# One core, selective scan, attention and experts in float32: q and k projected once per pair of heads, the half-head exchange of the rotary embedding made by DMA, keys prepared ahead of queries

## The chip, the core and the metric

The kernel runs on one core of a Trainium2 chip. A core has TensorE (PE, the matmuls; PEld is its weight load), VectorE (DVE), ScalarE (ACT), GpSimd (POOL) and SyncE (SP), which here only issues DMAs. The engines run apart from each other and wait on semaphores. The metric is the device time of one launch in microseconds. About 0.2% is what a measurement of this kernel can tell.

## The reference

Four sequences of 1024 tokens with 128 features go through a selective scan layer and then through attention with experts. The change touches the attention only, 16 heads of 64 features:

```python
q = (xn @ q_w + q_b).reshape(b, s, H, HD).transpose(0, 2, 1, 3)
k = (xn @ k_w + k_b).reshape(b, s, H, HD).transpose(0, 2, 1, 3)
v = (xn @ v_w + v_b).reshape(b, s, H, HD).transpose(0, 2, 1, 3)
q = _rope(q, theta)
k = _rope(k, theta)
scores = jnp.where(causal, jnp.einsum("bhqd,bhkd->bhqk", q, k) * scale, -jnp.inf)
ctx = jnp.einsum("bhqk,bhkd->bhqd", jax.nn.softmax(scores, axis=-1), v)
# _rope: x1, x2 = x[..., 0::2], x[..., 1::2]
# concatenate([x1 * cos - x2 * sin, x1 * sin + x2 * cos], axis=-1)
```

## The kernel before

A batch is one sequence. Each batch passes three stages with a barrier of all engines between them (`part_end`): the scan, the attention, the experts. The attention goes by pairs of heads, eight per batch. q and k of a pair lie transposed: 128 partitions (two heads of 64 features), 1024 tokens along the free dimension. Matrix products in full precision are made in parts: every operand is split into a rounded high part and the remainder, and `parts_product` (lines 1178 to 1182) makes three matmuls of 512 columns of them.

**Rotary embedding.** Within a head the even features lie in the lower 32 partitions and the odd ones in the upper 32. The embedding needs x times cosine plus the exchanged x (upper and lower 32 partitions swapped) times a signed sine. The kernel projects q and k twice: with the weights, and with a copy of the weights whose features are exchanged already (`w_pair` has four blocks: q, q exchanged, k, k exchanged). So there are eight projections per pair, numbered 0 to 7: for each half of 512 tokens, one for the cosine and one for the sine, q first. VectorE adds the bias to each and multiplies by the table (`turned_of`, L978) into `turned`, GpSimd adds the two products into `roped` (L538, in `prepare`).

**From roped to operands.** ScalarE rounds q and k of each head (`high`, L688) into `q_split` and `k_high`, VectorE makes the low part of q (`low`, L993), GpSimd copies k_high for the other half of the partitions (L441) and makes `k_low` (L550). Only then can the scores of the pair be made (L1320, L1321).

**Order.** The program of every engine is written out by hand, for each pair a `step` of 16 slots `t`. Slot `t` belongs to the unit of 128 queries `t // 2` and head `t % 2`, whose row of keys grows from 128 to 1024. TensorE in slot t: perhaps a projection for the next pair, pieces of the weighted values (L1341), the values of the next pair (L1305, slots 9 and 10), the output projection (L1356), then the transposes of the probabilities of unit t-1 (L1330), then the scores of unit t+2. These scores use the banks that the exponentials of unit t (L695 on ScalarE) have read, and wait for them. VectorE takes the projections, finds the smallest score of unit t+2 (L1003, or L1008 and L1010) and makes `low` in slots 7 and 8. ScalarE makes the exponentials of unit t, `high` for the next pair in slots 5 and 6 (q) and 9 and 10 (k), and copies the transposes out (L707). GpSimd's `prepare` for the next pair goes four additions, then `widen` (the inverses of this pair), then the copies of k_high and k_low; last `split_pair` splits the weights for the pair after. SyncE loads the weights of a pair two ahead (`load_pair`, L408).

Pair 0 of each batch is prepared in a prologue before the first step, with four banks for the projections; its step has no older pair to finish, and the last step (pair 7) has no next pair to prepare. The six steady steps between them are a loop of three turns of two steps. `x_at` counts how many results have passed through the bank X (7) and its partner 3, and gives each its place.

Of the kernel before, what the change touches and what calls it, by code (L numbers as in the profile page):

```python
# [7 lines left out]
ALU = mybir.AluOpType  # L8
ACT = mybir.ActivationFunctionType
# [84 lines left out]
X_ALL = 14 * PAIRS  # L94
X_PAIR = 14
# [8 lines left out]
LOW_AT = {7: 0, 8: 1}  # L104
# [8 lines left out]
def proj_bank(k):  # L113
    return 3 if k in (1, 3, 5) else 7


def x_at(p, kind, k, first, last):

    base = X_PAIR * p + 8
    if kind == "proj":  # L120
        return base + k + (2 if first else 0)
    if kind == "old":
        return base + (k if last else (8, 11)[k])
    if kind == "vals":
        return base + k + (10 if first else 9)
    return base + k + (2 if last else 12)


def program(nc, ins, out):
    with ExitStack() as ctx:  # L130
# [88 lines left out]
        w_pair_high = [sb(f"w_pair_high{i}", [P, 4, P], F32R, a_ctx) for i in range(2)]  # L219
        w_pair_low = [sb(f"w_pair_low{i}", [P, 4, P], F32R, a_ctx) for i in range(2)]  # L220
        w_pair = [sb(f"w_pair{i}", [P, 4, P], F32, a_ctx) for i in range(2)]
# [85 lines left out]
        x_out, x_taken = sem("x_out"), sem("x_taken")  # L307
        roped_ready, high_a, high_p = sem("roped_ready"), sem("high_a"), sem("high_p")
# [47 lines left out]
        GATE_BANK = 6  # L356

# [33 lines left out]
        def _(sp):  # L391
# [10 lines left out]
            with sp.Fori(0, BATCH) as b:  # L402
# [4 lines left out]
                def load_pair(pair, buf):  # L407
                    sp.dma_start(w_pair[buf][:, :, :], ins["w_pairs"][bass.ds(pair, 1), :, :, :].rearrange(  # L408
# [3 lines left out]
                load_pair(1, 1)  # L412
                with sp.Fori(0, PAIRS // 2 - 1) as r:
                    for k in range(2):

                        sp.wait_ge(w_pair_split, SPLITS * b + 2 * r + k + 1)
                        sp.sem_inc(passed, 1)
                        load_pair(2 * r + 2 + k, k)
                sp.wait_ge(w_pair_split, SPLITS * b + PAIRS - 1)
                sp.sem_inc(passed, 1)  # L420
                load_pair(PAIRS, 0)
# [24 lines left out]
        def _(pool):  # L446
# [27 lines left out]
            with pool.Fori(0, BATCH) as b:  # L474
# [1088 lines left out]
```

## Time and profile before

| | |
|---|---|
| median of 3 runs | 2507.6 us (2507.32 to 2508.99) |
| the profiled execution | 2507.55 us |
| its span, first to last instruction | 2505.6 us |
| mean granted clock of TensorE | 0.916 |
| busy: TensorE, weight loads, VectorE, ScalarE, GpSimd | 82%, 54%, 67%, 57%, 37% of the span |
| chain that ended last, by engine | PE 59%, DVE 20%, issue 10%, ACT 5%, POOL 4% |

The attention of the first batch takes from about 157 to 510 us of the trace: prologue to 183, first step to 217, steps of 40 us, the last one from 458. Busy shares of such a stage are averages; the timelines of one step say which wait ends last. A row of a timeline gives the start, the duration and, in brackets, how long the engine had been idle and what released it.

### The profile page before, as it was taken

How to read it: one execution, taken by the hardware profiler on the slowest of the kernel's cores; microseconds unless marked ns; L12 is line 12 of the kernel's file. 1: busy time of each engine (PE TensorE's matmuls, PEld its weight loads, DVE VectorE, ACT ScalarE, POOL GpSimd, SP SyncE). 2: the span in 40 equal slices, each digit the busy share in tenths (PEclk: the TensorE clock that was granted, in tenths of full speed). 3: DMA queues.
4: the chain of work that ended last, by engine and by line, in shares of the span. 5: the costliest groups of instructions: out<-in, count | busy, mean ns of one | idle time of the engine just before them, and what ended most of it. 6: DMA issues, size and time to landing. Idle time of an engine off the chain costs nothing.

```text
span 2505.6 us, 41253 instructions
## 1 busy us (share of the span) xinstructions
PE 2063.1 (82%) x10326; PEld 1363.4 (54%) x10326; DVE 1666.8 (67%) x2947; ACT 1440.3 (57%) x2785; POOL 920.0 (37%) x797
## 2 busy tenths in 40 slices
PE   3749999879675999987966699996996669999698
PEld 1236666547324666655732466664662256666466
DVE  3957676669485666647948666674794766666488
ACT  2517676647542766655744366674674346766366
POOL 1544343223164434313315444341332453434222
PEclk9879999979796999997979799999897979999899
DMA  2000000001000000001100000000110000000011
GB/s 60 0 26 5 9 8 0 1 28 40 10 0 26 10 5 8 0 1 34 34 10 0 26 10 5 8 0 9 30 30 10 13 14 8 9 4 0 11 34 32
DMA packets 36210, 35.48 MB, mean 14 GB/s; under 512 B 3992, under 2 KB 30976, under 8 KB 36096
## 3 DMA queue, kind: packets, MB, share of 16 engines
q1 hardware_dynamic: 36096, 34.14, 4.7%
q8 instruction: 50, 0.82, 0.1%
q14 instruction: 64, 0.52, 0.1%
HBM read 32.03 MB, written 2.10 MB: 14 GB/s over the span
## 4 chain that ended last, share of the span: by engine, by line
PE 59%; DVE 20%; issue 10%; ACT 5%; POOL 4%; DVEq 1%; ACTq 0%; DMA 0%; POOLq 0%; SPq 0%
PE ps L1341 10%; PE ps L1180 7%; PE ps L1181 7%; PE ps L1182 7%; PE ps L1330 6%; DVE state L930 6%; PE ps L1320 4%; PE ps L1321 4%; PE ps L1356 3%; PE ps L1448 2%; PE ps L1208 2%; DVE q_split L993 2%; PE ps L1172 2%; DVE bx L923 2%; DVE ps L1008 1%
## 5 line engine op out<-in xcount | busy, mean ns | idle before, releaser
L707 ACT ACTIVATE probsT<-ps 128x512 f32<-128x512 f32 (+3 forms) x768 | 349.6, 493 | 382.4 <-PE ps L1330 381.7
L695 ACT ACTIVATE probs<-ps,least 128x640 f32<-128x640 f32 (+7 forms) x512 | 380.6, 743 | 65.4 <-DVE least L1003 59.5
L1330 PE MATMUL ps<-ident,probs 128*128 128x128 f32 x2304 | 349.4, 279 | 10.4 <-ACT probsT L707 10.2
L1320 PE MATMUL ps<-k_high,q_split 128*128 128x512 f32 (+3 forms) x768 | 309.2, 403 | 57.8 <-POOL k_low L550 38.6
L1330 PEld LDWEIGHTS ps<-ident,probs 128*128 128x128 f32 x2304 | 262.9, 141 | 128.2 <-issue 91.6
L538 POOL TENSOR_TENSOR roped<-turned 128x512 f32<-128x512 f32 x128 | 192.6, 1506 | 286.1 <-DVE turned L978 274.2
L1341 PE MATMUL ps<-probsT,vals 128*64 128x512 f32 (+3 forms) x1536 | 290.4, 502 | 5.2 <-ACT probsT L707 5.2
L1003 DVE CUSTOM_DVE_ANT_0 ps<-ps,row_masks 128x128 f32<-128x128 f32 (+3 forms) x256 | 127.6, 499 | 235.2 <-PE ps L1321 232.5
L1010 DVE TENSOR_REDUCE least<-ps 128x1 f32<-128x640 f32 (+3 forms) x256 | 262.3, 1025 | 9.1
L1321 PE MATMUL ps<-k_low,q_split 128*128 128x512 f32 (+3 forms) x768 | 259.0, 349 | 0.0
L755 ACT ACTIVATE hid<-ps,cols 128x512 f32<-128x512 f32 x256 | 176.4, 689 | 105.2 <-PE ps L1182 77.1
L1138 DVE TENSOR_TENSOR hg_low<-hg,hg_high 128x512 fp32r<-128x512 f32 x256 | 232.4, 908 | 0.7 <-ACT hg_high L763 0.7
L492 POOL TENSOR_TENSOR cs<-state,c_rows 128x1024 f32<-128x1024 f32 x64 | 150.8, 2356 | 175.6 <-DVE state L930 175.6
L441 POOL TENSOR_SCALAR inverse_wide<-inverse 128x512 f32<-128x512 f32 x64 | 39.7, 621 | 465.8 <-DVE inverse L1014 465.8
L1133 DVE TENSOR_TENSOR hg<-hid,ps 128x512 f32<-128x512 f32 x256 | 174.6, 682 | 52.7 <-ACT hid L755 34.7
L1320 PEld LDWEIGHTS ps<-k_high,q_split 128*128 128x128 f32 x768 | 149.0, 194 | 104.3 <-ACT probs L695 51.3
L1008 DVE TENSOR_TENSOR ps<-ps,row_masks 128x128 f32<-128x128 f32 x256 | 75.1, 294 | 151.2 <-PE ps L1321 148.2
L1341 PEld LDWEIGHTS ps<-probsT,vals 128*64 128x64 f32 x1536 | 95.3, 137 | 146.2 <-issue 129.6
L441 POOL TENSOR_SCALAR w_high<-w 128x256 fp32r<-128x256 f32 x128 | 56.8, 443 | 289.1 <-PE ps L1182 286.6
L763 ACT ACTIVATE hg_high<-hg 128x512 fp32r<-128x512 f32 x256 | 159.5, 623 | 1.9 <-PE ps L1182 1.4
L550 POOL TENSOR_TENSOR k_low<-roped,k_high 64x1024 fp32r<-64x1024 f32 x64 | 154.2, 2409 | 11.5 <-POOL k_high L441 6.5
L1321 PEld LDWEIGHTS ps<-k_low,q_split 128*128 128x128 f32 x768 | 149.0, 194 | 11.5
(213 smaller groups left out, 4252.2 us busy)
## 6 DMA issues: line engine op xcount, KB each, us to landing
w<-in_w SPq DMA_DIRECT2D x128, 128.0 KB, 2.0
w_pair<-in_w_pairs SPq DMA_DIRECT2D x36, 256.0 KB, 2.7
xin<-in_x SPq DMA_DIRECT2D x5, 512.0 KB, 3.9
out<-acc SPq DMA_DIRECT2D x4, 512.0 KB, 4.1
pos<-in_c_pos SPq DMA_DIRECT2D x1, 512.0 KB, 5.5
v_w<-in_v_w SPq DMA_DIRECT2D x1, 512.0 KB
o_w<-in_o_w SPq DMA_DIRECT2D x1, 512.0 KB
v_b<-in_v_b SPq DMA_DIRECT2D x1, 512.0 KB
```

Source lines behind the costliest of these rows:

```text
L538: pool.tensor_tensor(roped[:, k, c * HALF:(c + 1) * HALF], turned[:, 0, g % 2, :], turned[:, 1, g % 2, :], ALU.add).then_inc(roped_ready, 1)
L695: act.activation(probs[:, t % 2, 0:width(t)], banks(2 * (t % 2))[:, 0:width(t)], ACT.Exp, bias=least[:, t:t + 1], scale=-1.0, accum_out=ro ...
L707: act.activation(dst, ps[:, T_BANK + g % 2, 0:k1 - k0], ACT.Copy).then_inc(t_taken, 1)
L755: act.activation(hid[:, c, :], ps[:, c, :], ACT.Gelu, bias=cols[:, bass.ds(C_B1 + e, 1)]).then_inc(hid_ready, 1)
L1010: dve.tensor_reduce(least[:, t:t + 1], scores, AX_X, ALU.min).then_inc(least_ready, 1)
L1138: dve.tensor_tensor(hg_low[:, buf, :], hg[:, buf, :], hg_high[:, buf, :].bitcast(F32), ALU.subtract).then_inc(hg_low_ready, 1)
L1180: pe.matmul(o, w_high, x_high, start=first, stop=False, skip_group_check=True)
L1181: pe.matmul(o, w_high, x_low, start=False, stop=False, skip_group_check=True)
L1320: pe.matmul(o, q, k_high[par][h][:, k0:k1], start=True, stop=False)
L1321: made = pe.matmul(o, q, k_low[par][h][:, k0:k1], start=False, stop=True)
L1330: made = pe.transpose(ps[:, T_BANK + g % 2, at - k0:at - k0 + P], probs[:, t % 2, at:at + P], ident[:, :])
L1341: made = pe.matmul(ps[HD * g:HD * (g + 1), CTX_BANK, at:HALF].rearrange("p (i q) -> p i q", q=P), vals[par][:, j, g, :], probsT[c][:, g, p ...
```

## The change

- q and k are projected once: `w_pair` holds two blocks (every second one of the array in memory), and a pair has four projections instead of eight: k's two halves first, then q's. They stand in slots 0, 2, 4 and 6 and use bank X alone.
- VectorE multiplies each projection by the cosine and by the sine table; the sign of the sine table is turned, since the product is now signed before the exchange.
- SyncE exchanges the sine product: `swap` issues four DMAs of 32 partitions by 512 elements per half, from `turned` into `roped`, 16 per pair. Before each it waits until the half is in `turned` and, before the first of k and of q, until the previous pair's operands have been made from `roped`.
- GpSimd waits for the four DMAs and adds the cosine product into `roped` in place. It adds k's halves, makes k's copies and low parts, and then adds q's halves; `widen` follows at the end.
- ScalarE rounds k in slots 5 and 6 and q in 9 and 10. VectorE's `low` of q moves from slots 7 and 8 to 11 and 12.

```diff
-X_PAIR = 14
+X_PAIR = 10
+PROLOGUE_X = 6
+PROJ_AT = (0, 2, 4, 6)
-LOW_AT = {7: 0, 8: 1}
+LOW_AT = {11: 0, 12: 1}
...
+                def swap(p, x_of):
+                    n = b * PAIRS + p
+                    for g in range(4):
+                        j, c = divmod(g, 2)
+                        if c == 0:
+                            sp.wait_ge(high_a, 4 * n + 2 + 2 * j)
+                            sp.sem_inc(passed, 1)
+                            sp.wait_ge((low_p, low_d)[j], 2 * n + 2)
+                            sp.sem_inc(passed, 1)
+                            sp.wait_ge(high_p, 2 * n + 2)
+                            sp.sem_inc(passed, 1)
+                        sp.wait_ge(x_taken, X_ALL * b + x_of(g) + 1)
+                        sp.sem_inc(passed, 1)
+                        for to in range(0, P, QUARTER):
+                            at = to ^ QUARTER
+                            sp.dma_start(roped[to:to + QUARTER, j, c * HALF:(c + 1) * HALF],
+                                         turned[at:at + QUARTER, 1, g % 2, :]).then_inc(swapped[g % 2], 16)
+                def step(p, buf, first):
+                    sp.wait_ge(w_pair_split, SPLITS * b + p + 1)
+                    sp.sem_inc(passed, 1)
+                    load_pair(p + 2, buf)
+                    swap(p + 1, lambda g: x_at(p, "proj", g, first, False))
...
                 def prepare(p, par, x_of, between):
-                    for g in range(4):
-                        k, c = divmod(g, 2)
-                        pool.wait_ge(x_taken, X_ALL * b + x_of(2 * g + 1) + 1)
-                        pool.wait_ge(high_a, 4 * n + 2 + 2 * k)
-                        pool.wait_ge((low_d, low_p)[k], 2 * n + 2)
-                        pool.wait_ge(high_p, 2 * n + 2)
-                        pool.tensor_tensor(roped[:, k, c * HALF:(c + 1) * HALF], turned[:, 0, g % 2, :],
-                                           turned[:, 1, g % 2, :], ALU.add).then_inc(roped_ready, 1)
-                    between()
+                    def add(g):
+                        j, c = divmod(g, 2)
+                        pool.wait_ge(swapped[g % 2], DMA_ALL * (2 * n + g // 2 + 1))
+                        part = roped[:, j, c * HALF:(c + 1) * HALF]
+                        pool.sem_inc(passed, 1)
+                        pool.tensor_tensor(part, turned[:, 0, g % 2, :], part, ALU.add).then_inc(roped_ready, 1)
+                    add(0)
+                    add(1)
...
+                    add(2)
+                    add(3)
+                    between()
...
+                    for i, table in enumerate((cos_t, sin_t)):
+                        made = dve.scalar_tensor_tensor(turned[:, i, g % 2, :], ps[:, bank, :],
+                                                        cols[:, bass.ds(C_QK + 4 * s + 2 * (1 - j), 1)], table[:, sl],
+                                                        ALU.add, ALU.mult)
+                    made.then_inc(x_taken, 1)
```

GpSimd, a steady step's `prepare`, before, from the third addition on (`roped<-turned` is an addition, `inverse_wide` is widen):

```order
L538 TENSOR_TENSOR roped<-turned 128x512
L533 ISA
L538 TENSOR_TENSOR roped<-turned 128x512
L519 ISA
L521 ISA
L441 TENSOR_SCALAR inverse_wide<-inverse 128x512
L526 REGISTER_ALU
L541 REGISTER_ALU
L441 TENSOR_SCALAR k_high<-roped 64x1024
L546 REGISTER_ALU
L441 TENSOR_SCALAR k_high<-roped 64x1024
L546 REGISTER_ALU
```

The same place now, from the additions of k to those of q:

```order
L560 TENSOR_TENSOR roped<-turned,roped 128x512 x2
L564 ISA
L465 TENSOR_SCALAR k_high<-roped 64x1024
L569 REGISTER_ALU
L465 TENSOR_SCALAR k_high<-roped 64x1024
L569 REGISTER_ALU
L572 REGISTER_ALU
L573 TENSOR_TENSOR k_low<-roped,k_high 64x1024
L572 REGISTER_ALU
L573 TENSOR_TENSOR k_low<-roped,k_high 64x1024
L557 ISA
L560 TENSOR_TENSOR roped<-turned,roped 128x512 x2
```

The additions of q, which stood ahead of the copies, now stand behind both k_low.

SyncE, the steady loop (two steps), before:

```order
L408 ISA
L408 DMA w_pair<-in_w_pairs 128x512
L416 REGISTER_ALU
L408 ISA
L408 DMA w_pair<-in_w_pairs 128x512
L413 REGISTER_ALU
L413 COMPARE_AND_BRANCH
```

One step of it now:

```order
L409 DMA w_pair<-in_w_pairs 128x2x128
L421 ISA
L423 ISA
L427 ISA
L431 DMA roped<-turned 32x512 x4
L427 ISA
L431 DMA roped<-turned 32x512 x4
L421 REGISTER_ALU
L427 ISA
L431 DMA roped<-turned 32x512 x4
L427 ISA
L431 DMA roped<-turned 32x512 x4
```

Sixteen transfers within the core's memory stand behind each load of weights. TensorE, slots 1 and 2 of a steady step, where projections 1 and 2 and a value product stand (before):

```order
L1321 MATMUL ps<-k_low,q_split 128x256
L1180 MATMUL ps<-xn_high,w_pair_high 128x512
L1181 MATMUL ps<-xn_low,w_pair_high 128x512
L1182 MATMUL ps<-xn_high,w_pair_low 128x512
L1336 REGISTER_ALU
L1337 ISA
L1341 MATMUL ps<-probsT,vals 64x512 x4
L1328 ISA
L1330 MATMUL ps<-ident,probs 128x128
L1316 REGISTER_ALU
```

And now:

```order
L1350 MATMUL ps<-k_low,q_split 128x256
L1365 REGISTER_ALU
L1366 ISA
L1370 MATMUL ps<-probsT,vals 64x512 x4
L1357 ISA
L1359 MATMUL ps<-ident,probs 128x128
L1345 REGISTER_ALU
L1349 MATMUL ps<-k_high,q_split 128x256
L1350 MATMUL ps<-k_low,q_split 128x256
L1324 ISA
L1209 MATMUL ps<-xn_high,w_pair_high 128x512
L1210 MATMUL ps<-xn_low,w_pair_high 128x512
```

The projection ahead of slot 1's value product is gone; the one behind it stays.

## Rows read from the trace of the kernel before

**Rows 1.** Busy time by stretch: us, PE, PEld, DVE, ACT, POOL, granted clock, DMA share, GB/s.

```profile
157.00:183.00 26.00, 12.51 (x53) 10.44 (x54) 13.07 (x15) 6.47 (x7) 20.13 (x13) 0.70 0.08 20
...
261.00:300.00 39.00, 36.68 (x228) 26.52 (x224) 25.26 (x47) 26.76 (x60) 16.12 (x12) 1.00 0.02 8
```

**Rows 2.** Groups by line and shape: count, busy us, mean ns, idle before.

```profile
L1180 PE MATMUL ps<-xn_high,w_pair_high 128*128 128x512 f32 x256 | 114.0, 445 | 17.2 <-DVE xn_low L971 15.0 <-issue 2.2
...
L1182 PE MATMUL ps<-xn_high,w_pair_low 128*128 128x512 f32 x256 | 106.6, 416 | 0.0
```

**Rows 3.** TensorE's timeline in one steady step: start us, us, engine, line, [idle before <-releaser].

```profile
257.11 0.46 PE L1180 MATMUL ps<-xn_high,w_pair_high 128*128 128x512 f32 x1
...
259.81 1.94 PE L1341 MATMUL ps<-probsT,vals 128*64 128x512 f32 x8
...
281.19 1.16 PE L1305 MATMUL ps<-v_w,xnT 128*128 x8 [1.12 <-DVE vals L984]
...
282.65 0.47 PE L1320 MATMUL ps<-k_high,q_split 128*128 128x512 f32 x1
...
297.59 0.49 PE L1180 MATMUL ps<-xn_high,w_pair_high 128*128 128x512 f32 x1 [0.27 <-issue]
```

**Rows 4.** ScalarE's timeline in the same step.

```profile
258.59 1.09 ACT L707 ACTIVATE probsT<-ps 128x512 f32<-128x512 f32 x2 [0.48 <-PE ps L1330]
...
278.53 1.06 ACT L688 ACTIVATE k_high<-roped 64x1024 fp32r<-64x1024 f32 x1
...
280.11 0.91 ACT L695 ACTIVATE probs<-ps,least 128x768 f32<-128x768 f32 x1
```

**Rows 5.** VectorE's timeline in the same step.

```profile
258.37 0.75 DVE L978 SCALAR_TENSOR_TENSOR turned<-ps,cols,cos_t 128x512 f32<-128x512 f32 x1 [0.40 <-PE ps L1182]
...
275.08 1.22 DVE L993 SCALAR_TENSOR_TENSOR q_split<-roped,q_split 64x1024 fp32r<-64x1024 f32 x1
```

**Rows 6.** GpSimd's timeline in the same step.

```profile
270.06 1.28 POOL L538 TENSOR_TENSOR roped<-turned 128x512 f32<-128x512 f32 x1 [3.71 <-DVE turned L978]
...
282.46 1.04 POOL L441 TENSOR_SCALAR k_high<-roped 64x1024 fp32r<-64x1024 f32 x1 [0.27 <-POOL inverse_wide L441]
...
284.90 2.37 POOL L550 TENSOR_TENSOR k_low<-roped,k_high 64x1024 fp32r<-64x1024 f32 x1 [0.16 <-POOL k_high L441]
```

**Rows 7.** DMA issues of the page: KB each, median us to landing.

```profile
w<-in_w SPq DMA_DIRECT2D x128, 128.0 KB, 2.0
w_pair<-in_w_pairs SPq DMA_DIRECT2D x36, 256.0 KB, 2.7
...
cols<-in_cols SPq DMA_DIRECT2D x1, 43.5 KB, 1.8
```

**Rows 8.** SyncE's timeline where a batch's experts begin: four issues in a row.

```profile
510.71 1.77 SPq L424 DMA_DIRECT2D w<-in_w  x4
```

**Rows 9.** The loads of w, view by tile: fastest, median and slowest landing.

```profile
DMA to landing us min/median/max: 1.9/2.0/3.0
```

**Rows 10.** TensorE's timeline at the first batch's attention prologue and first step.

```profile
162.80 0.79 PE L1180 MATMUL ps<-xn_high,w_pair_high 128*128 128x512 f32 x1 [3.73 <-DVE xn_low L971]
...
181.95 0.47 PE L1320 MATMUL ps<-k_high,q_split 128*128 128x128 f32 x1 [9.66 <-POOL k_low L550]
...
182.86 0.73 PE L1180 MATMUL ps<-xn_high,w_pair_high 128*128 128x512 f32 x1
```

**Rows 11.** VectorE's timeline, the same prologue.

```profile
164.61 0.75 DVE L978 SCALAR_TENSOR_TENSOR turned<-ps,cols,cos_t 128x512 f32<-128x512 f32 x1 [1.95 <-PE ps L1182]
```

**Rows 12.** GpSimd's timeline, the same prologue.

```profile
179.37 2.34 POOL L550 TENSOR_TENSOR k_low<-roped,k_high 64x1024 fp32r<-64x1024 f32 x1 [0.16 <-POOL k_low L550]
```

**Rows 13.** TensorE's timeline in the first step.

```profile
203.26 0.48 PE L1320 MATMUL ps<-k_high,q_split 128*128 128x512 f32 x1
```

**Rows 14.** TensorE's timeline in the first batch's last step.

```profile
466.06 0.44 PE L1330 MATMUL ps<-ident,probs 128*128 128x128 f32 x2
470.43 0.38 PE L1167 MATMUL ps<-partial,mean_of 128*128 128x2 f32 x2 [3.93 <-DVE partial L868]
```

More of the change, by code:

```diff
@@ L122, in x_at @@
     if kind == "old":
-        return base + (k if last else (8, 11)[k])
+        return base + (k if last else (4, 7)[k])
     if kind == "vals":
-        return base + k + (10 if first else 9)
-    return base + k + (2 if last else 12)
+        return base + k + (6 if first else 5)
+    return base + k + (2 if last else 8)
 def program(nc, ins, out):
@@ L307, in program @@
         x_out, x_taken = sem("x_out"), sem("x_taken")
+        swapped = [sem(f"swapped{i}") for i in range(2)]
         roped_ready, high_a, high_p = sem("roped_ready"), sem("high_a"), sem("high_p")
@@ L544, in prepare @@
                         pool.sem_inc(passed, 1)
-                        pool_copy(pool, k_high[par][h][other, :], roped[own, 1, :]).then_inc(high_p, 1)
+                        pool_copy(pool, k_high[par][h][other, :], roped[own, 0, :]).then_inc(high_p, 1)
                         pool.wait_ge(high_p, 2 * n + h + 1 + 2)
@@ L687, in high @@
                     act.wait_ge(roped_ready, 4 * n + 2 * k + 2 + 2)
-                    act.activation((q_split, k_high)[k][par][h][own, :], roped[own, k, :], ACT.Copy,
-                                   scale=(-SCALE, 1.0)[k]).then_inc(high_a, 1)
+                    act.activation((k_high, q_split)[k][par][h][own, :], roped[own, k, :], ACT.Copy,
+                                   scale=(1.0, -SCALE)[k]).then_inc(high_a, 1)
                 def exponentials(n, t):
@@ L1035, in step @@
                     for t in range(UNITS_A):
-                        if t < 8 and not last:
-                            turned_of(n + 1, p + 1, at("proj", t), t, proj_bank(t))
+                        if t in PROJ_AT and not last:
+                            g = PROJ_AT.index(t)
+                            turned_of(n + 1, p + 1, at("proj", g), g, X_BANK)
                         if t == SPREAD_AT[1] + 1 and not first:
@@ L1059, in step @@
                             smallest(n + 1, t + 2 - UNITS_A)
-                for k in range(8):
-                    turned_of(b * PAIRS, 0, k, k, PROLOGUE_BANK[k % 4])
+                for g in range(4):
+                    turned_of(b * PAIRS, 0, g, g, PROLOGUE_BANK[g])
                 for c in range(2):
-                    values(0, 0, 8 + c, c, PROLOGUE_BANK[(8 + c) % 4])
+                    values(0, 0, 4 + c, c, PROLOGUE_BANK[c])
                 for h in range(2):
@@ L1366, in step @@
                     for t in range(UNITS_A):
-                        if t < 8 and not last:
-                            if t == 0:
+                        if t in PROJ_AT and not last:
+                            g = PROJ_AT.index(t)
+                            if g == 0:
                                 pe.wait_ge(w_pair_split, SPLITS * b + p + 2)
-                            bank_free(at("proj", t) - (1 if 0 < t < 7 else 0))
-                            project(t, 1 - par, proj_bank(t))
+                            bank_free(at("proj", g))
+                            project(g, 1 - par, X_BANK)
                         if t == SPREAD_AT[1] and not first:
@@ L1402, in _ @@
                 pe.wait_ge(w_pair_split, SPLITS * b + 1)
-                for x in range(10):
-                    if x >= 4:
-                        bank_free(x - 3)
-                    if x < 8:
-                        project(x, 0, PROLOGUE_BANK[x % 4])
-                    else:
-                        values(0, x - 8, PROLOGUE_BANK[x % 4])
+                for g in range(4):
+                    project(g, 0, PROLOGUE_BANK[g])
+                for c in range(2):
+                    bank_free(c + 1)
+                    values(0, c, PROLOGUE_BANK[c])
                 for t in range(2):
```

53 lines of the change are left out of this document (23 added, 30 removed).

## The prediction, made before the changed kernel was run

> **What bounds the kernel now.** I read first the busy time by stretch: between 261 and 300 us, one steady step of the attention (one pair of heads), TensorE is busy 36.68 of 39 us at full clock and no other engine over 27 [rows 1]. So a step looks bound by TensorE, and the projections are a part of it: 24 matmuls of 512 columns per pair, of some 0.42 us each [rows 2]. Half of them go. The reader should next look at which waits a step contains, in the timelines of one step, 257.11 to 297.59, 40.5 us [rows 3]. A step has 16 slots (0 to 15). TensorE hardly waits up to slot 7; at slot 10 it idles 1.12 us for VectorE's vals, and the scores of slot 10 start at 282.65 [rows 3]. VectorE is behind there because its two q_split operations of 1.22 us stand in slots 7 and 8 [rows 5]. After slot 10 TensorE is nearly closed up to the next step. So whatever sets the scores of slot 10 sets the length of the step. Besides the steady steps (six per batch) there are, per batch, a prologue that prepares pair 0 with nothing beside it, a first step (pair 0) and a last one (pair 7), which projects nothing.
>
> **What is removed, and what stays in the way.** Twelve matmuls per pair go. At full clock they follow each other every 0.23 us (257.11, 257.41, and so on), so four products less are 2.8 us less of TensorE in a steady step. Not all of it shortens even the first half. The product of slot 1 sits before the first value product (L1341), which starts at 259.81 because it waits for ScalarE's copy of the last turned block, 258.59 plus 1.09 [rows 3, 4]: there the removed 0.7 us becomes idle time. The other three (slots 3, 5, 7) are worth 2.1 us, if nothing else is late. VectorE makes the same eight products; they only stand in four slots instead of eight. GpSimd's four additions (1.28 us each) stay, and its splitting of the weights halves, where it had time to spare.
>
> **What is added: the exchange by DMA.** Each half of q and k now needs, after its sine product, four DMAs of 64 KB from SyncE, and only then GpSimd's addition. No transfer inside SBUF is in the trace; the nearest rows are loads: 43.5 KB land in 1.8 us, 128 KB in 2.0, 256 KB in 2.7 [rows 7], and four issues in a row take 1.77 us, 0.44 each [rows 8]. I take 0.1 for SyncE's wait, 3 x 0.44 for the issues ahead of the last, 1.85 for the last to land (between the first two loads) and 0.1 for GpSimd's wait: **3.4 us** from VectorE's last product to the addition, where the trace has about 0.1. The bounds: 1.9 us if the four cost no more than one (1.8 and a wait); 4.5 if the last takes the 3.0 us of the slowest load of w [rows 9].
>
> The Trainium skill (DMA: Bandwidth & Descriptors, Rules for kernel authors) speaks against the cut: two transfers to disjoint parts of the partitions serialize on the same 16 engines, so one transfer should be used. Taken fully (four landings one behind another, 7.4 us) this would put 4 us more on each exchange. The trace does not agree: the four loads issued 0.44 apart each land in 1.9 to 3.0 us [rows 8, 9].
>
> **A steady step, followed through.** I use the clock of the step at 257.11. Product 0 is unchanged; VectorE starts its cosine at 258.37 and, with the sine right behind it, ends at 259.7 [rows 5]; the exchange ends at 263.1, the addition at 264.4. Product 1 (second half of k) now stands in slot 2 and starts as late as what stood there, at about 262.0, since slot 1 gained nothing. VectorE ends its pair of products at 264.6, the exchange ends at 268.0, the addition at **269.3**. ScalarE wants k for its rounded copy in slot 5, at about 268 once the first half is shorter, and gets it at 269.4; scores of slot 6 wait for ScalarE about 0.9 us, which takes back part of the 2.1.
>
> Behind 269.3 GpSimd has its chain in the new order: two copies of k_high (1.04 and 0.2 between), two k_low (2.37 and 0.16) [rows 6], and only then the two additions of q (1.28 and 0.2). That is 2.5 + 5.1 + 2.9 = 10.5 us: q is ready at **279.8**. The additions of q need nothing of k_low; they are merely queued behind it. ScalarE's copy of q stands in slot 9, where k_high stood, at 278.53; after it come the copies out of PSUM and the exponentials of slot 10, started at 280.11 and 0.91 long [rows 4], for which the scores of slot 10 (they reuse their banks) wait. Now: 279.8 + 1.05 + 0.65 + 0.91 = 282.4, so scores at 282.5 against 282.65. **The step gains about 0.1 us instead of 2.1.** The rest of the step is as before; the two q_split operations are now in slots 11 and 12, where VectorE waits 1.5 to 2.1 us for scores and hides them. If that cover were gone they would cost up to 1.2 each.
>
> Bounds of a steady step: with an exchange of 1.9 us q is there at 278.3 or before, other waits take over, and the gain is at most 1.4 us (ScalarE then reaches q at about 277.7). With 4.5 us the loss is 1.0.
>
> **The prologue.** Before: scores start at 181.95, after the last k_low, 179.37 plus 2.34 [rows 10, 12]. After: k's first half is turned from 164.61 [rows 11] to 166.0, its second half to 167.3. SyncE is still issuing for the first until 167.7, so the second lands at 170.8 and is added by 172.1. Then copies and k_low to 179.6 (5.1 + 2.5 again), the additions of q to 182.5, ScalarE's two copies of q (1.05 each) to 184.7 and VectorE's second q_split (1.22) to 186.1. Scores start at 186.3: **+4.3 us** per batch. The queries that come last now have three engines behind them.
>
> **The first step.** It has no older pair's work to cover anything. It starts at 182.86 [rows 10]. Product 1 can start when VectorE has emptied the one bank, at 186.0, at the low clock; turned by 189.2, exchanged by 192.6, added by 193.9; plus 10.5 gives q at 204.4. ScalarE's copy 1.05, copy out 0.65, exponentials 0.91: scores of slot 10 at 207.1 where the trace has 203.26 [rows 13]. **+3.9 us** per batch. The last step has no change.
>
> **Sum.** Per batch 4.3 + 3.9 - 6 x 0.1 = 7.6; four batches +30.4 us. The profiled execution took 2507.55 us (span 2505.6 and 1.95 around it), equal to the median 2507.6, so 2538 us. SyncE issues nothing else during these steps but one weight load, and all else is untouched.
>
> **The rivals.**
> (1) Faster: the exchange ends soon enough that q never is the last thing. It decides at an exchange of about 2.3 us. For it: a single small load lands in 1.8 [rows 7]. Against it: four issues alone cost 1.3 before the last one starts [rows 8]. At 1.9 us: prologue +2.8, first step +2.4, steady -1.4 each: 5.2 - 8.4 = -3.2 per batch, 2495 us. Chance 0.17.
> (2) No change: an exchange near 2.5 us, steady steps -0.9, prologue and first step +6.4 together: +1 per batch, 2511. Chance 0.08.
> (3) Slower than my forecast by the exchange: 4.5 us gives (5.4 + 5.0 + 6 x 1.0) x 4 = 66, 2573. Chance 0.15.
> (4) TensorE's clock falls at the new stall ahead of slot 10 (some 2 us of idle time in 3.7 us, from 278.9 to 282.5). In the last step the granted clock fell from 2.4 to 1.2 GHz when TensorE had waited 3.93 us, to 470.43 [rows 14]; at the present waits of 1.12 us the row of the steady step shows 1.00 [rows 1]. One spell costs about 2 us, as the matmuls after 182.86 stand 0.43 instead of 0.23 apart for some ten of them. In 24 steps: 48 us more, 2586. Chance 0.08, since the new stall is broken by value products.
> Forecast itself: 0.52.
>
> The Trainium skill (TensorE: Matmul & The Clock Gate, HAM oscillation) has idle gaps longer than a few microseconds throw the clock back; that is what would make (4), and the row at 470.43 agrees with it.
>
> **How the numbers follow.** A measurement of this kernel tells about 0.2% from no change. Slower by more: forecast, (3), (4), 0.75; same 0.08; faster 0.17. The range 2500 to 2578 takes in both ends of the exchange save their outermost microseconds, and most of (1).
>
> **What the profile after would show.** Right: 512 DMA issues of 64 KB (4 x 4 x 32) landing some 1.9 us after issue; GpSimd's third addition starting right behind k_low; ScalarE idle before its copy of q in slot 9, released by the addition; TensorE's busy time down by some 160 us (384 matmuls of 0.42) with the idle time before the scores and value matmuls up by more; prologue ending near 186, steady steps still 40.3 to 40.5 us. Wrong: if ScalarE's copy of q never waits in steady steps, or if steps are 39 us or shorter, it is rival (1); if landings stretch with four in flight, (3); if the granted clock in a steady step is under 1.00, (4).

## The result and the profile after

The changed kernel takes 2547.6 us (2537.85 to 2551.09, 4 runs) beside 2508.3 us for the kernel before on the same chip: ratio 1.0148, 95% interval 1.0117 to 1.0179, or +39.3 us. The profiled execution took 2551.09 us (span 2549.2 against 2505.6), so the trace has 43.6 us to explain. The page of the changed kernel: busy time by engine, the chain of work that ended last by engine, and the new DMA's count, size and landing.

```profile
PE 1996.8 (78%) x9942; PEld 1303.3 (51%) x9942; DVE 1650.7 (65%) x2947; ACT 1445.9 (57%) x2785; POOL 853.3 (33%) x797
...
PE 43%; DVE 16%; POOL 15%; issue 11%; ACT 7%; DMA 3%; SPq 3%; ACTq 1%; DVEq 1%; POOLq 0%
...
roped<-turned SPq DMA_DIRECT2D x512, 64.0 KB, 2.0
```

GpSimd (POOL), busy a third of the time, is 15% of the chain, and the DMA with SyncE's issuing 6%. One steady step of the changed kernel, from 267.70 to 310.72 us, answers to [rows 3 to 6]. It is the longest of the 24 (43.0 us, the mean is 40.70): its exchange of k's second half took 4.5 us, where 20 of the 24 steps have 4.05 to 4.12, and TensorE's clock falls in it. Those 20 steps show the same chain with shorter waits, and three rows of one of them follow below. First VectorE's last product of k and SyncE's four issues for it:

```profile
274.32 0.74 DVE L1005 SCALAR_TENSOR_TENSOR turned<-ps,cols,sin_t 128x512 f32<-128x512 f32 x1
275.15 2.41 SPq L431 DMA_DIRECT2D roped<-turned  x4
```

Then GpSimd's chain. Its second addition of k, k_high and k_low, and only behind them the two additions of q:

```profile
279.57 1.28 POOL L560 TENSOR_TENSOR roped<-turned,roped 128x512 f32<-128x512 f32 x1 [3.81 <-DMA roped<-turned]
...
281.36 1.04 POOL L465 TENSOR_SCALAR k_high<-roped 64x1024 fp32r<-64x1024 f32 x1 [0.51 <-POOL roped L560]
...
283.79 2.36 POOL L573 TENSOR_TENSOR k_low<-roped,k_high 64x1024 fp32r<-64x1024 f32 x1 [0.16 <-POOL k_high L465]
...
288.94 2.51 POOL L560 TENSOR_TENSOR roped<-turned,roped 128x512 f32<-128x512 f32 x2 [0.27 <-POOL k_low L573]
```

And what waits for it: ScalarE's copies of k and q, and TensorE at three places, the first of them where the removed product of slot 1 stood, idle as forecast.

```profile
280.88 1.06 ACT L714 ACTIVATE k_high<-roped 64x1024 fp32r<-64x1024 f32 x1 [2.28 <-POOL roped L560]
...
291.49 1.06 ACT L714 ACTIVATE q_split<-roped 64x1024 fp32r<-64x1024 f32 x1 [2.71 <-POOL roped L560]
```

```profile
270.40 1.94 PE L1370 MATMUL ps<-probsT,vals 128*64 128x512 f32 x8 [0.66 <-ACT probsT L733]
...
283.03 0.50 PE L1349 MATMUL ps<-k_high,q_split 128*128 128x512 f32 x1 [1.30 <-ACT probs L721]
...
293.08 0.77 PE L1359 MATMUL ps<-ident,probs 128*128 128x128 f32 x5 [1.41 <-ACT probsT L733]
```

The reader should see one chain in these three engines: product, exchange, GpSimd's queue, ScalarE's in-order queue, TensorE. The sine products of q end at 279.13 and 282.94 and their exchanges land 3.9 us later, at about 283.0 and 286.9; the additions start at 288.94, since they stand behind 5 us of k_low.

The same waits in the step behind it, from 310.72 to 350.98 us, one of the 20: ScalarE at k and at q, TensorE ahead of the transposes of slot 10.

```profile
323.47 1.06 ACT L714 ACTIVATE k_high<-roped 64x1024 fp32r<-64x1024 f32 x1 [1.82 <-POOL roped L560]
333.77 1.06 ACT L714 ACTIVATE q_split<-roped 64x1024 fp32r<-64x1024 f32 x1 [2.41 <-POOL roped L560]
```

```profile
335.36 0.77 PE L1359 MATMUL ps<-ident,probs 128*128 128x128 f32 x5 [1.10 <-ACT probsT L733]
```

To see where the 43.6 us are I took from both traces the time from a batch's first projection to its first scores (prologue), from there to GpSimd's second widening of the factors (first step), and from one such widening to the next. Means over the four batches:

| per batch, us | before | after | predicted | measured |
|---|---|---|---|---|
| prologue | 19.7 | 25.2 | +4.3 | +5.5 |
| first step | 39.5 | 43.7 | +3.9 | +4.3 |
| six steady steps | 6 x 40.26 | 6 x 40.70 | -0.6 | +2.7 |
| last step | 36.3 | 37.5 | 0 | +1.15 |
| start of the first projection | | | | -0.6 |

The five rows together, over four batches, are +52 us in the attention. The stages without any edit gave 8 back: the experts take 109.3 us instead of 110.8 in three of four batches, and one of the three stretches from there to the next attention 136.3 instead of 139.5. Experiments 7 and 8 have no exchange and get such gifts too.

### The profile page after: what moved, and what is told of

The parts are those of the page before. It is cut to its first block, busy times and chain, and to the rows that moved or that the text cites. A ratio compares the mean times of both kernels' runs of the same rounds, so it can differ in the third digit from the quotient of the medians.

```text
span 2549.2 us, 40901 instructions
## 1 busy us (share of the span) xinstructions
PE 1996.8 (78%) x9942; PEld 1303.3 (51%) x9942; DVE 1650.7 (65%) x2947; ACT 1445.9 (57%) x2785; POOL 853.3 (33%) x797
## 4 chain that ended last, share of the span: by engine, by line
PE 43%; DVE 16%; POOL 15%; issue 11%; ACT 7%; DMA 3%; SPq 3%; ACTq 1%; DVEq 1%; POOLq 0%
PE ps L1370 6%; POOL k_low L573 6%; PE ps L1209 5%; DVE state L956 5%; PE ps L1211 5%; PE ps L1210 5%; POOL roped L560 4%; PE ps L1359 4%; PE ps L1349 3%; PE ps L1385 3%; DMA roped<-turned 3%; POOL k_high L465 3%; SPq L431 3%; PE ps L1350 2%; PE ps L1476 2%
## 5 line engine op out<-in xcount | busy, mean ns | idle before, releaser
L1349 PE MATMUL ps<-k_high,q_split 128*128 128x512 f32 (+3 forms) x768 | 316.2, 412 | 136.3 <-DVE q_split L1021 75.3
L1359 PE MATMUL ps<-ident,probs 128*128 128x128 f32 x2304 | 355.7, 282 | 42.2 <-ACT probsT L733 42.0
L1350 PE MATMUL ps<-k_low,q_split 128*128 128x512 f32 (+3 forms) x768 | 264.8, 357 | 0.0
L560 POOL TENSOR_TENSOR roped<-turned,roped 128x512 f32<-128x512 f32 x128 | 161.5, 1273 | 242.9 <-DMA roped<-turned 234.3
```

What stands on the lines that cost most here:

```text
L560: pool.tensor_tensor(part, turned[:, 0, g % 2, :], part, ALU.add).then_inc(roped_ready, 1)
L1349: pe.matmul(o, q, k_high[par][h][:, k0:k1], start=True, stop=False)
L1350: made = pe.matmul(o, q, k_low[par][h][:, k0:k1], start=False, stop=True)
L1359: made = pe.transpose(ps[:, T_BANK + g % 2, at - k0:at - k0 + P], probs[:, t % 2, at:at + P], ident[:, :])
```

## Experiments

Times are ratios to runs of the kernel before on the same chip.

**1. The additions of q ahead of k_low.** Nothing but the place of two calls in GpSimd's program:

```diff
                     pool.wait_ge(high_p, 2 * n + h + 1 + 2)
+                add(2)
+                add(3)
                 for h in range(2):
                     ...k_low...
-                add(2)
-                add(3)
                 between()
```

> The changed kernel with one move on GpSimd: the two additions of q stand ahead of the two k_low, not behind them. Theory (the queue behind k_low makes q late): q is ready about 5 us earlier, ScalarE no longer waits at its copy of q in slot 9, steady steps go from 40.1 and 40.9 us to about 39.4, the first step and the prologue end about 2 us earlier each. That is 24 x 1.1 + 4 x 4 = 42 us less: about 2505 us. Rival (the exchange of k, which ScalarE awaits in slot 5, or the clock sets the step, and the queue on GpSimd only fills the wait): at most 10 us less, 2538 us or more.

Measured: 2496.11 us, ratio 0.9945 (0.9928 to 0.9961), faster than both kernels. Steady steps 38.74 us on the mean, 2.0 less than in the changed kernel. ScalarE no longer waits at q; GpSimd in a steady step:

```profile
279.46 1.27 POOL L560 TENSOR_TENSOR roped<-turned,roped 128x512 f32<-128x512 f32 x1 [0.69 <-DMA roped<-turned]
282.11 1.29 POOL L560 TENSOR_TENSOR roped<-turned,roped 128x512 f32<-128x512 f32 x1 [1.38 <-DMA roped<-turned]
283.35 2.37 POOL L575 TENSOR_TENSOR k_low<-roped,k_high 64x1024 fp32r<-64x1024 f32 x1
```

The additions now wait for their DMAs, k_low for them. So the place of these two calls is worth 51 us, more than the whole loss of the change. Experiment 2 adds that the loss needs both the order and the exchange: with the same order and no exchange nothing is lost. Expected were 2505 us, in other parts: steady steps gave 2.0 us where 1.1 were expected, the first step 0.9 (43.7 to 42.9) and the prologue 0.4 where 2 each were.

**2. No exchange.** The additions take the sine product of the same half; the exchange of half heads, a part of the computation, is left out.

```diff
-    for to in range(0, P, QUARTER):
-        sp.dma_start(roped[...], turned[...]).then_inc(swapped[g % 2], 16)
...
-    pool.wait_ge(swapped[g % 2], ...)
-    pool.tensor_tensor(part, turned[:, 0, g % 2, :], part, ALU.add)
+    pool.wait_ge(x_taken, X_ALL * b + x_of(g) + 1)
...
+    pool.tensor_tensor(part, turned[:, 0, g % 2, :], turned[:, 1, g % 2, :], ALU.add)
```

> The changed kernel with the DMA exchange left out: GpSimd adds the sine product of the same partitions at once, so the rotary embedding is incomplete; everything else, the order included, stays. It says what half the projections are worth by themselves. Theory: q is ready 4 us earlier, nothing waits for it, a steady step gains 1.4 us on the kernel before (39.0), the prologue is 0 to 2 us longer than before because q now passes three engines at its end, the first step is as before: 2508 - 24 x 1.3 + 4 x 1 = 2480 us. Rival (the step is bound by the exponentials and by VectorE anyway, and TensorE's saving is worth nothing): 2500 us or more.

Measured: 2443.42 us, ratio 0.974 (0.9724 to 0.9756). The expectation (2480 us, steady steps of 39.0) is missed by 37 us downwards. Steady steps are 37.68 us on the mean, 2.6 less than in the kernel before. That is the worth of all the rest of the change together: half the projections, keys first, the low parts in slots 11 and 12. I had allowed 2.1 us for the projections; what is theirs of the 2.6 this run does not separate. The exchange costs 104 us in the changed kernel, with its order of GpSimd's queue.

**3 and 4. Two DMAs, eight DMAs.** With two, each of 128 KB from 64 partitions, whole heads are exchanged instead of halves, so the rotary part is not the reference's. With eight the data are those of the changed kernel, in pieces of 32 KB.

```diff
-    for to in range(0, P, QUARTER):
-        at = to ^ QUARTER
+    for to in range(0, P, HD):
+        at = to ^ HD
...
```

> The changed kernel with two DMAs of 64 partitions per half instead of four of 32: the bytes are the same, but whole heads are exchanged instead of half heads. Two issues of 0.6 us less per exchange, so 4.1 becomes 2.9 us. Theory (the exchange is on the path that sets prologue, first step and steady step): 1.2 us or more per prologue (two exchanges queue on SyncE there, so up to 2.4), 1.2 per first step, 0.7 per steady step: 24 x 0.7 + 4 x 3 = 29 us less, about 2518 us. Rival (the exchange is hidden in the steady steps and only the prologue shows it): 6 to 10 us less, 2538 us.

> The changed kernel with each of the four DMAs cut in two of 256 columns: the same bytes, eight issues of 0.6 us per exchange, so 4.1 becomes 6.5 us. Theory (on the path): 2.4 us per steady step and first step, 2.4 to 4.8 per prologue: 24 x 2.4 + 4 x 6 = 80 us more, about 2628 us. Rival (hidden in steady steps): 15 to 25 us more, about 2568 us.

Measured: 2512.39 us with two, ratio 1.0021 (1.001 to 1.0032); 2672.97 with eight, 1.0656 (1.0638 to 1.0674). The issues and landings, one line's view of each kernel (ns of one issue, fastest, median, slowest), two first, then eight:

```profile
L431 SPq DMA_DIRECT2D roped<-turned x256: 461/508/1417, 164.5 to 2292.9; - x128
...
DMA to landing us min/median/max: 2.2/2.3/3.9
```

```profile
L432 SPq DMA_DIRECT2D roped<-turned x1024: 507/590/1892, 165.5 to 2456.5; - x171
...
DMA to landing us min/median/max: 1.7/1.8/3.6
```

From the end of the last sine product of k to its addition, in steady steps, the traces show 3.1, 4.1 and (with eight) 6.5 us for the first half of k; for the second 3.1, 4.1 and 7.4 on the mean (6.9 to 9.1). Issues ahead of the last plus one landing plus 0.2 give 0.5 + 2.3 + 0.2 = 3.0, 3 x 0.6 + 2.0 + 0.2 = 4.0 and 7 x 0.6 + 1.8 + 0.2 = 6.2: what another DMA adds to the exchange is its issue.

Two came as forecast (2518). Eight missed its 2628 us by 45: steady steps of 44.3 us are 3.6 more than with four, where 2.4 were expected. In all 24 of them the granted clock is 0.92 to 0.96 on the mean, where 22 of the changed kernel's 24 have 1.00, so part of the price is TensorE's clock; how much is not separated. The Trainium skill (DMA: Bandwidth & Descriptors, Rules for kernel authors) has transfers to disjoint parts of the partitions serialize; as four landings one behind another they would take 8 us, and the trace has 4.1. Its advice, fewer and larger transfers, is right all the same, for SyncE's sake.

**5 and 6. Queries first again.** All four additions in a row, then the widening, the copies of k and k_low, as before the change; TensorE's projections, VectorE's products and ScalarE's copies change their order with them. In the second kernel VectorE's low parts of q go back to slots 7 and 8 too, so that only the single projection and the DMAs are left of the change.

```diff
-    add(0)
-    add(1)
-    ...copies of k, k_low...
-    add(2)
-    add(3)
+    for g in range(4):
+        add(g)
+    between()
+    ...copies of k, k_low...
```

> The exchange by DMA stays, but queries go first again: all four additions on GpSimd in a row, then the key copies and the two k_low subtractions; VectorE's low parts stay in slots 11 and 12. Theory (what costs in the changed kernel is that two additions stand behind 7.6 us of copies and k_low, not the exchange alone and not which operand comes first): as with the additions moved ahead, steady steps 38.0 to 39.5, in all 2497 us (2488 to 2510). Rival (keys first is what the kernel needs, because k_low is the longest chain, and with keys last it is late for the next step's first scores): 2520 or more, with TensorE waiting for k_low at the first scores of a step.

> The same with queries first, and VectorE's two low parts of q back in slots 7 and 8, as in the kernel before: only the single projection and the exchange by DMA are left of the change. Theory (VectorE stands behind the copy of q, which now comes 4 us later, and in slots 7 and 8 it holds up the row minima of those slots): 1 to 2 us more per steady step than with slots 11 and 12, in all 2525 us (2510 to 2550). Rival (VectorE has slack there, the slots of the low parts do not matter): within 5 us of the run with queries first and slots 11 and 12.

Measured: 2527.64 us, ratio 1.0068 (1.0051 to 1.0085), and 2562.44 us, 1.0207 (1.0188 to 1.0226). Both are misses upwards, by 31 and 37 us. The first rival's value (2520 or more) came, but not its mechanism: the first scores of a step wait 0.38 us, as in the kernel before. What has grown is TensorE's wait for VectorE ahead of the output projection in slot 14, here 1.15 us where the kernel before has 0.32:

```profile
305.00 1.13 PE L1383 MATMUL ps<-o_w,ctxT 128*128 x8 [1.15 <-DVE ctxT L1046]
```

Queries first is 31 us slower than keys first with the additions early, in the prologue (26.2 against 24.9), in the first step (45.2 against 42.9) and in the steady steps (39.5 against 38.7). VectorE is behind there because its low parts meet k_low:

```profile
296.80 2.56 DVE L1019 SCALAR_TENSOR_TENSOR q_split<-roped,q_split 64x1024 fp32r<-64x1024 f32 x1
```

```profile
295.91 2.37 POOL L574 TENSOR_TENSOR k_low<-roped,k_high 64x1024 fp32r<-64x1024 f32 x1 [0.16 <-POOL k_high L465]
298.44 3.16 POOL L574 TENSOR_TENSOR k_low<-roped,k_high 64x1024 fp32r<-64x1024 f32 x1 [0.16 <-POOL k_low L574]
```

VectorE's low part, 1.22 us before [rows 5], takes 2.56 beside GpSimd's k_low: it ends at 299.36, 1.1 us behind the k_low that had started ahead of it (298.28), and the next k_low ends 2.2 us behind it. Besides, GpSimd's copies of k now stand behind a widening that waits 2.55 us for VectorE. In the steady steps keys first keeps the two apart. How much of the 31 us is the order of keys and queries and how much the place of the widening is not separated in the steps; the prologue has no widening, and 1.3 us per batch are lost there too. The version with slots 7 and 8 (steady steps of 41.0, 1.5 more than with slots 11 and 12, as its theory had it) shows that moving the low parts was a gain in the steady steps: its TensorE waits up to 2.3 us for VectorE's vals at slot 10. Its first step is 2.5 us shorter, though (42.7 against 45.2).

**7. The kernel before with its low parts in slots 11 and 12.**

```diff
-LOW_AT = {7: 0, 8: 1}
+LOW_AT = {11: 0, 12: 1}
```

> The kernel before with one edit: VectorE's two low parts of q in slots 11 and 12 in place of 7 and 8. Theory (in the kernel before, the scores of slot 10 wait in the end for VectorE, which does 2.4 us of low parts in slots 7 and 8): about 1 us less per step, 7 steps by 4 batches, 2482 us (2470 to 2495). Rival (slot 10 is set by the other work of VectorE and by ScalarE, and the low parts cost the same wherever they stand): 2508 us, within 5.

Measured: 2497.97 us, ratio 0.9955 (0.9939 to 0.9972). The time lies between the two theories, and the trace gives it to neither: the attention is slower, not faster (343.9 us a batch against 342.7; steady steps 40.44 against 40.26). Of the 1.2 us per batch, the steady steps are 1.1 and the last step, which has no edit, 1.0; the prologue and the first step gave 1.0 back. In a steady step TensorE's wait at slot 10 falls from 1.12 us to 0.44, and the one ahead of the output projection of slot 14 grows from 0.32 to 1.13 and more, because the low parts now meet k_low:

```profile
293.62 1.13 PE L1356 MATMUL ps<-o_w,ctxT 128*128 x8 [1.13 <-DVE ctxT L1020]
```

The groups of the two kernels, before first (ns, fastest, median, slowest):

```profile
L993 DVE SCALAR_TENSOR_TENSOR q_split<-roped,q_split x64: 1218/1220/1987, 173.1 to 2291.7; 64x1024 fp32r<-64x1024 f32 x64
```

```profile
L993 DVE SCALAR_TENSOR_TENSOR q_split<-roped,q_split x64: 1946/1976/3026, 173.0 to 2294.3; 64x1024 fp32r<-64x1024 f32 x64
```

The 4.9 us lost there are more than paid by stages without an edit: the experts take 109.2 us in all four batches where before has 110.9, and the three stretches behind them 136.8 instead of 139.4, 14 us together.

**8. A plain delay.** The kernel before with the statistics behind the attention made twice.

```diff
-    moments(lambda i: acc[:, i, :], TILES)
+    moments(lambda i: acc[:, i, :], TILES, 2)
```

> The kernel before, with the statistics behind the attention (8 instructions, 1.64 us) made twice, nothing else: a plain delay of 1.7 us per batch on the path between attention and experts. Rival (a delay on the path costs what it is): 4 x 1.7 = 6.8 us more, 2515 us. Theory (the experts and the stage behind them take 110.9 and 139.4 us or 109.2 and 136.3 us, by where TensorE's granted clock rises in them, and that hangs on when they start): some of the four batches go over to the short pair, each time 4.7 us less, so that the sum is not 2515 but between 2496 and 2511, with those two values and no third in the stages.

Measured: 2508.78 us, ratio 1.0001 (0.9992 to 1.0011). The stage with the delay grew from 24.47 to 26.14 us in each batch, 6.7 in all, and the experts took 109.23 to 109.25 instead of 110.8 to 110.9, 6.5 in all. The stretch behind them stayed at 139.4: it went over in no batch, so its two values are another switch than the experts'. Busy time by stretch at the experts' start, before, then with the delay, at the same place of the program (there the delayed run is 5.3 us later, 2.2 of it from the start of the program and 1.4 from a slower first attention, both without an edit; the column ahead of the last two is the granted clock):

```profile
534.00:538.00 4.00, 3.33 (x9) 2.60 (x10) 2.26 (x8) 2.42 (x3) 0.00 (x0) 0.50 0.00 0
538.00:542.00 4.00, 3.31 (x15) 2.13 (x14) 1.08 (x2) 3.32 (x7) 0.00 (x0) 0.87 0.00 0
```

```profile
539.00:543.00 4.00, 2.73 (x14) 1.88 (x14) 2.50 (x9) 3.11 (x4) 0.00 (x0) 0.94 0.00 0
```

The stretch from 539 answers to the one from 534, and TensorE is at 2.4 GHz in nearly all of it, where the kernel before is at 1.2: the clock rises nearly 5 us earlier in the program. A shift of a few us in what stands ahead went with another place in the experts where the clock rises, and that pays 1.6 us a batch or does not. That the delay itself moved it, and not the two other shifts, one trace does not show.

**9. The copies of k in slots 7 and 8**, with the additions early, and alone in the changed kernel:

```diff
-HIGH_AT = {5: (0, 0), 6: (0, 1), 9: (1, 0), 10: (1, 1)}
+HIGH_AT = {7: (0, 0), 8: (0, 1), 9: (1, 0), 10: (1, 1)}
```

> The changed kernel with GpSimd's additions of q ahead of the two k_low, and ScalarE's two copies of k in slots 7 and 8 in place of 5 and 6. Theory (in the run with the additions moved, ScalarE still waits 2.5 us at k_high in a steady step and 3.8 us in the first step, in order, so that the exponential behind it and TensorE wait too): steady steps 37.3 to 38.6, first step 41 or less against 43, in all 2478 us (2465 to 2488). Rival (the wait goes over to k_low, which the copies gate, and from there to the rest of GpSimd's chain): 2496 us or more.

> The changed kernel with ScalarE's copies of k in slots 7 and 8 in place of 5 and 6, and GpSimd's order left as the change has it (additions of q behind k_low). Theory (one chain: additions of k, copies, k_low, additions of q on GpSimd sets when the q copy of slot 9 can start, so what ScalarE saves earlier in the step it waits for at slot 9): steady steps as in the changed kernel, 40 to 41.5, the q copy's wait longer than 2.7 us, in all 2547 us (2538 to 2552). Rival (the two waits add up, and each can be taken away by itself): 23 us less, as between the two runs with the additions moved, 2524 us.

Measured: with the additions early 2473.07 us, ratio 0.9856 (0.984 to 0.9872); alone 2621.1, ratio 1.0451 (1.0434 to 1.0468). The same edit gains 23 us there and loses 74 here. Early, the wait at k goes (steady steps 38.05, first step 40.5), and nothing else gets late, since q is ready before its slot. Alone, ScalarE and TensorE in a steady step show

```profile
296.53 1.06 ACT L714 ACTIVATE q_split<-roped 64x1024 fp32r<-64x1024 f32 x1 [3.69 <-POOL roped L560]
```

```profile
298.12 1.33 PE L1359 MATMUL ps<-ident,probs 128*128 128x128 f32 x5 [3.38 <-ACT probsT L733]
299.16 0.80 PE L1349 MATMUL ps<-k_high,q_split 128*128 128x512 f32 x1
299.75 0.63 PE L1350 MATMUL ps<-k_low,q_split 128*128 128x512 f32 x1
```

The two stalls have become one of 3.38 us, and the matmuls behind it stand 0.6 us apart instead of 0.31: the clock fell to 1.2 GHz. Each of the 24 steady steps has this stall and a granted clock of 0.92 or 0.96 on its mean, and they last 43.4 us. Theory (2547 us) and rival (2524) both failed. The theory was right that q's wait grows when k's goes (3.7 us, where 20 of the changed kernel's steps have 1.8 at k and 2.4 to 2.5 at q); but q is rounded 24.3 us into the step instead of 23.2, and the clock was left out. Of the 2.7 us that a step grew, the later q explains 1.1. The other 1.6 are about what a fall of the clock cost in the changed kernel (1.8 and 1.2 us, below); that they are the clock's is inferred from this, not separated.

**10. The exchange issued by two queues in the prologue**, on top of the fastest version: ScalarE's queue issues the second and fourth exchange, or only the second (the edit of the latter is shown).

```diff
...
+    act.wait_ge(x_taken, X_ALL * b + 2)
...
+    for to in range(0, P, QUARTER):
...
+        act.dma_start(roped[to:to + QUARTER, 0, HALF:2 * HALF], turned[...]).then_inc(swapped[1], 16)
     for k in range(2):
         for h in range(2):
             high(b * PAIRS, 0, k, h)
```

> The fastest version so far (additions of q ahead of k_low, copies of k in slots 7 and 8), and in the prologue ScalarE's queue issues the exchanges of the second and fourth sine product, SP's the other two. Theory (in the prologue the second exchange takes 5.4 us instead of 4.1 because SP still issues the first one's four transfers, 0.6 us each): 1.2 us less per batch, 4 batches, 2468 us (2463 to 2471), with the time from the second sine product to its addition at 4.1 to 4.3 us. Rival (the transfers, not their issuing, are what follow one another): 2473 us, the time unchanged at 5.4.

> The version with the additions of q ahead of k_low and the copies of k in slots 7 and 8, and in the prologue ScalarE's queue issues one exchange only, that of k's second half; its copies of k come right behind it. Theory (in the run with two queues the exchange fell to 4.4 us, and the gain was lost because ScalarE's copies of k, in order behind the exchange of q, came at 174.2 instead of 170.2, and k_low behind them): the copies of k at about 170.5 on the time of that run, the prologue 1.0 to 1.4 us shorter than 24.85, in all 2468 us (2463 to 2472). Rival (the prologue is set by the two low parts, VectorE's and GpSimd's running at once at 2.8 us each, wherever the exchange ends): prologue 24.3 or more, 2472 us.

Measured: 2471.59 us (0.986, 0.9844 to 0.9877) and 2471.92 us (0.9857, 0.9841 to 0.9874), neither to be told from 2473.07; both theories had 2468. The second exchange did fall, from 5.45 to 4.4 and 4.45 us, so its excess in the prologue was SyncE still issuing the first. The prologue did not follow: in the first kernel ScalarE issued q's exchange ahead of its copies of k, in the second q's last exchange, both halves again from SyncE, ended where it had. In both, and in the kernel without them, VectorE's two low parts run beside k_low, here in the second:

```profile
181.20 5.54 DVE L1032 SCALAR_TENSOR_TENSOR q_split<-roped,q_split 64x1024 fp32r<-64x1024 f32 x2 [6.30 <-ACT q_split L716]
```

That is 5.54 us for the two instead of 2.44. The value of the rival (prologue 24.9) held; whether the low parts or the last exchange set it was not separated.

## Why the prediction held, step by step

The forecast was 2538 us against 2547.6 measured, inside its range, and its mechanism is the one that the runs show: moving two calls out from behind k_low takes the loss away. What was off are terms.

- **The exchange, 3.4 us estimated.** Measured 4.1 in steady steps, and 4.5 for the second half of k in one steady step of each batch. The landing was right (2.0 against 1.85); the issue was not: 0.60 us each, where I took the 0.44 of the loads [rows 8]. In the prologue the second exchange took 5.44 from its product, as SyncE was behind by more.
- **The steady step, -0.1 us.** Measured +0.45. In the step shown, q is ready 23.75 us into it (291.45) where I had 22.7, and the scores of slot 10 start 26.4 us in where before has 25.5: k's second exchange took 4.5 us for 3.4, and only this one is on the path to q. In the 20 steps where it took 4.1, q is rounded 23.05 to 23.2 us in, 0.4 to 0.5 later than forecast, and ScalarE waits 1.8 us at k (1.4 predicted) and 2.4 to 2.5 at q (1.3). This is the term that was sized worst: 24 x 0.55 = 13 us too little, 3 of them from two falls of the clock.
- **The prologue +4.3 and the first step +3.9** came at +5.5 and +4.3. In the prologue I had 3.5 us for the second exchange, which took 5.44; in the first step it took 4.7 to 4.9.
- **The last step, 0.** Measured +1.15. It has no edit; its granted clock is 0.57 from 482 to 490 us, where before has 0.80 at the same place. Before first:

```profile
466.00:474.00 8.00, 4.07 (x16) 2.21 (x16) 6.28 (x23) 2.57 (x8) 0.82 (x2) 0.80 0.00 0
```

```profile
482.00:490.00 8.00, 5.26 (x16) 2.67 (x16) 4.49 (x16) 2.56 (x8) 0.81 (x2) 0.57 0.00 1
```

- **All else untouched.** It was not: 8 us came back in the experts and behind them. The attention's terms were too small by 22 us, and this gift, which nothing in the forecast foresaw, took 8 of them away: the trace has 43.6 us for the 30.4 forecast. So the total is better than its parts, and that much is luck.
- **TensorE's busy time down by 160 us.** Measured 66. The 0.42 us of a matmul overlap with the next; busy time counts their spacing, 0.23, so 384 are 88 us. The other 22 are in four groups of matmuls that are as many as before but busy 22 us longer (transposes, scores and value products), as matmuls at the low clock are; the mean granted clock is 0.910 here and 0.916 before. The slip did not enter the sum, which used 0.23. (The two rows that the forecast quotes for this pace, 257.11 and 257.41, stand 0.30 apart; those behind them 0.23.)
- **The worth of the halved projections, at most 2.1 us a step.** Without the exchange the rest of the change gains 2.6, the moved low parts and the keys ahead included. And the forecast did not ask what another order would do: with GpSimd's additions early, the exchange at 4.1 us and all, the kernel is faster than before.
- **Rival (4), the clock.** It did not come in every step, but it came: in the step shown, behind the stall of 1.41 us at 293.08, the output projection takes 1.91 us and the value products 2.43, where in the next step they take 1.05 and 1.72.

```profile
295.08 1.91 PE L1385 MATMUL ps<-o_w,ctxT 128*128 x8
296.92 2.43 PE L1370 MATMUL ps<-probsT,vals 128*64 128x512 f32 x8
```

Two of the 24 steady steps are over a microsecond longer than their like in other batches (43.16 and 42.27 against 41.3 and 41.1). I priced a spell at 2 us; these two cost 1.8 and 1.2. The wait ahead of the second does not tell it from the others: of the 11 steps in which TensorE waits 1.17 to 1.19 us at this place it alone fell, and of the 12 with 1.09 or 1.10 none. The Trainium skill (TensorE: Matmul & The Clock Gate, HAM oscillation) ties the fall to idle gaps between bursts of matmuls; here gaps of 1.41 and 1.18 us went ahead of the two falls.

## What to carry to other kernels

An engine's queue is a dependency that no tile shows: before adding a latency to an operand, list what stands ahead of each consumer in its engine's order, and let what is due first go first, above all what costs nothing to move. Price a stall in TensorE at the clock behind it too: when two stalls of 0.85 and 1.1 us became one of 3.38, the clock fell in all 24 steps instead of two. (The sum of the stalls grew as well, so that joining them was the cause is not shown.) When a total moves by less than half a per cent, split it into stages before believing a cause: stages without an edit moved by up to 14 us here.

## What the runs showed of the hardware

- **An issue costs 0.6 us** for a DMA of 64 KB or 32 KB inside SBUF, 0.51 for one of 128 KB over 64 partitions, where loads of 128 KB over 128 partitions took 0.33 to 0.44; landings were 1.8, 2.0 and 2.3 us for 32, 64 and 128 KB.
- **VectorE and GpSimd slow each other.** VectorE's low part takes 1.22 us alone and 1.95 to 3.25 beside k_low, whose own time goes from 2.37 to 3.16. In the kernel before, a GpSimd addition beside it took 2.31 us instead of 1.28. The Trainium skill (SBUF — State Buffer, SBUF: two separate sides) has a VectorE operation with two SBUF inputs and a GpSimd operation that reads SBUF exclude each other from a shared pair of ports; the rows of experiment 5 agree, as VectorE's operation and the k_low behind it each end about their own time (1.1 and 2.2 us) after the one ahead.
- **The place where TensorE's clock rises in a stage moves in steps**: over the 14 kernels and four batches each the experts took 109.1 to 109.4 us or 110.7 to 110.9 and nothing between, and a kernel with a delay of 1.67 us per batch on the path took no longer in total.
- **The clock can fall at short stalls**: it fell in all 24 steady steps with a stall of 3.38 us at slot 10, and in two of the changed kernel's 24, behind 1.41 and 1.18 us; ten more steps with 1.17 to 1.19 us kept 2.4 GHz.
